# Two context units copied ahead of an exponential and of masked scores, in the second slot of the first duo

## The edit

In the second slot of the first duo of each batch, ACT takes the copies of the slot's units before the exponential of the pair t + 2 (t the first pair of the duo), where it took them after it. DVE takes the low parts of the same units before the masked scores of the fourth pair, where it took them after. The other duos keep their order, and TensorE's program is the same.

```diff
@@ -1315,8 +1315,11 @@
                             gap_on_scalar(nc, act, keep, 0)
                         units_hi(d, 0)
                         probs_out(2 * d + 1)
+                        if d == 0:
+                            units_hi(d, 1)
                         next_exponentials(2 * d)
-                        units_hi(d, 1)
+                        if d > 0:
+                            units_hi(d, 1)
                         next_exponentials(2 * d + 1)
                         units_hi(d, 2)
                     act.wait_ge(values_done, (b + 1) * NP + 2)
@@ -1438,8 +1441,11 @@
                         if beside:
                             beside(2 * d)
                         probs_out(2 * d + 1)
+                        if d == 0:
+                            units_rest(d, 1)
                         next_scores(2 * d + 1)
-                        units_rest(d, 1)
+                        if d > 0:
+                            units_rest(d, 1)
                         if d == 1 and former and former[-1] is AT_R:
                             centre(nc, dve, keep, half - 1)
                         if beside:
```

## What the kernel has to compute

```python
# x: 16 x 56 x 256, cond: 16 x 1500 x 256, H = 16 heads of 16
q = _w8a8_linear(x, wq, bq).reshape(B, N, H, D).transpose(0, 2, 1, 3)
k = (cond @ wk.T + bk).reshape(B, L, H, D).transpose(0, 2, 1, 3)
v = (cond @ wv.T + bv).reshape(B, L, H, D).transpose(0, 2, 1, 3)
scores = jnp.einsum('bhnd,bhld->bhnl', q, k) * inv_sqrt_d + mask[:, None]
attn = jax.nn.softmax(scores, axis=-1)
o = jnp.einsum('bhnl,bhld->bhnd', attn, v)
o = o.transpose(0, 2, 1, 3).reshape(B, N, C)
return _w8a8_linear(o, wo, bo)
```

## Where the time went without the edit

| what | value |
|---|---|
| median of 3 runs | 944.69 us (939.76 to 948.96) |
| the profiled execution's own time | 950.29 us |
| its span | 948.6 us |
| PE busy | 811.3 us (86%) |
| DVE busy | 569.8 us (60%) |
| ACT busy | 554.9 us (58%) |
| DVE L1381 waits for ACT L1270 | 41.1 us in 44 waits |
| PE and PEld L1118 wait for DVE L1381 | 21.2 and 27.9 us in 30 waits each |
| ACT L1279 waits for the DMA into k_stack | 28.9 us in 10 waits |

### Profiler output for the unedited kernel

The page is one execution under the profiler, slowest core; times in us unless marked ns, Lnnn a source line. Parts: engine busy times, 40 slices in busy tenths (PEclk is TensorE's granted clock), DMA queues, the critical chain, the costliest instruction groups (busy, mean ns, idle before and its releaser), DMA issues. The chain is left out here.

```text
span 948.6 us, 19297 instructions
## 1 busy us (share of the span) xinstructions
PE 811.3 (86%) x7771; PEld 680.6 (72%) x7771; DVE 569.8 (60%) x1090; ACT 554.9 (58%) x945; POOL 71.1 (7%) x84
## 2 busy tenths in 40 slices
PE   4945689989998999999999999999999989957855
PEld 3533478777877787778787878788788878745644
DVE  3795465645664566556656675666566646745746
ACT  2613156756675667666767676676667756733323
POOL 1021000000000000000000000000000000061633
PEclk8965799999999999999999999999999999977979
DMA  6009566675758575757576766676667664561231
GB/s 179 13 19 273 142 144 172 148 183 116 182 127 181 120 181 133 183 126 178 137 170 154 159 165 147 161 160 166 147 160 161 165 128 96 116 186 31 69 107 39
DMA packets 70279, 133.34 MB, mean 141 GB/s; under 512 B 24112, under 2 KB 53464, under 8 KB 70104
## 3 DMA queue, kind: packets, MB, share of 16 engines
q1 hardware_dynamic: 66016, 123.39, 54.8%
q0 software_dynamic: 2048, 7.34, 2.8%
q10 hardware_dynamic: 2128, 1.38, 0.5%
HBM read 52.59 MB, written 5.57 MB: 61 GB/s over the span
## 5 line engine op out<-in xcount | busy, mean ns | idle before, releaser
L1296 ACT ACTIVATE probsT<-ps_T 125x448 f32<-125x448 f32 x376 | 191.4, 544 | 170.4 <-PE ps_T L1168 154.5
L1398 DVE CUSTOM_DVE_ANT_0 scores<-ps_scores,mask_sb 112x1500 f32<-112x1500 f32 x128 | 219.7, 1717 | 76.5 <-PE ps_scores L1146 63.3
L1168 PE MATMUL ps_T<-ident,scores 112*128 112x112 f32 (+1 forms) x1536 | 196.3, 264 | 32.6 <-ACT probsT L1296 21.6
L1168 PEld LDWEIGHTS ps_T<-ident,scores 112*128 112x128 f32 (+1 forms) x1536 | 173.9, 147 | 60.2 <-ACT probsT L1296 30.4
L1284 ACT ACTIVATE scores<-scores,shift 112x1500 f32<-112x1500 f32 x128 | 197.2, 1542 | 2.8 <-issue 2.1
L1126 PE MATMUL ps_proj<-room,wkvT 128*128 128x500 f32 x576 | 164.0, 423 | 4.1 <-DVE room L1381 3.3
L1134 PE MATMUL ps_proj<-wkvT,room 128*125 128x256 f32 x1152 | 158.6, 287 | 7.3 <-DVE v_sb L1376 7.2
L1134 PEld LDWEIGHTS ps_proj<-wkvT,room 128*125 128x125 f32 x1152 | 145.3, 187 | 16.2 <-DVE v_sb L1376 7.4
L1385 DVE SCALAR_TENSOR_TENSOR room<-ps_proj,xbk,room 128x500 fp32r<-128x500 f32 x96 | 70.8, 738 | 117.3 <-ACT room L1279 117.2
L1126 PEld LDWEIGHTS ps_proj<-room,wkvT 128*128 128x128 f32 x576 | 107.5, 200 | 27.1 <-issue 5.0
L1146 PE MATMUL ps_scores<-k_stack,q_stack 96*112 96x500 f32 x384 | 118.3, 417 | 5.4 <-DVE shift L1398 5.4
(11 more groups left out here) (257 smaller groups left out, 572.5 us busy)
## 6 DMA issues: line engine op xcount, KB each, us to landing
k_stack<-room SPq DMA_DIRECT2D x384, 187.5 KB, 4.1
ctx_rows<-in_ctx SPq DMA_DIRECT2D x48, 500.0 KB
mask_sb<-in_mask_BxSxS_ff SPq DMA_DIRECT2D x32, 328.1 KB
q_stack<-q_hi SPq DMA_DIRECT2D x32, 112.0 KB, 5.6
q_hi<-k_stack SPq DMA_DIRECT2D x4, 448.0 KB, 3.8
q_lo<-k_stack SPq DMA_DIRECT2D x4, 448.0 KB, 4.0
q_stack<-q_lo SPq DMA_DIRECT2D x16, 112.0 KB, 5.5
x_sb<-in_x SPq DMA_DIRECT2D x1, 896.0 KB, 6.6
```

Of the source, the lines that this page charges most:

```text
L1168: last = nc.tensor.transpose(ps_T[0:wide, (TB * t + k) % 2, j * PN:(j + 1) * PN], scores[:, t % 2, key:key + wide], keep["ident"][0:PN, 0:PN])
L1296: nc.scalar.activation(probsT[:, t % 2, k * TC:(k + 1) * TC], ps_T[0:LT, (TB * t + k) % 2, 0:TC * PN].rearrange("p (j n) -> p j n", j=TC), ...
L1398: nc.vector.tensor_tensor_reduce(out=split(scores[:, t % 2], NC), in0=ps_scores[0:PN, :, 0:LC], in1=split(mask_sb[:, a], NC), scale=-1.0, ...
```

## Timing with the edit

The kernel now needs 3.3% more time.

The changed kernel takes 975.51 us (median of 10 runs, 970.72 to 980.96) against 943.34 us (10 runs, 938.8 to 953.7): a ratio of 1.0334, with a 95% interval of 1.0293 to 1.0375. The loss is 32 us, nearly twice the 17 us of the sum.

The account below looks back on a forecast made before the run. No single engine is full; TensorE's first duo waits on a chain ending in ACT's copy of the context's third chunk. 15 batches x 1.15 us give 17 us more, so 960 us, 950 to 967 in 8 of 10 cases.

Parts of the forecast that it names:

- the 17 us of the sum: First duo, 15 batches with the slot filled: each about 1.15 us longer, 15 x 1.15 = 17 us in all.
- The masked scores start 2.3 us later, the exponential of the fourth pair 1.15 us later, and the copy of X20 behind it as much.: First duo: scores move from 321.18 to near 323.5 us, using up 1.17 us of slack; X20's copy 325.60 to about 326.75.
- The slip starts with DVE, where the masked scores now stand behind the low parts.: First duo on DVE: low parts take 1.26 us, end near 323.5 us, and only then the fourth pair's masked scores start.
- What TensorE gains on X20 and V00 is lost.: First duo: X20 may start about 1.2 us earlier, but copies of X20 and V wait for the fourth pair's exponential.
- The low part, the next transpose, the V copy and the duo after it follow by 1.15 us, so 15 x 1.15 = 17 us.: Behind X20's copy in the first duo: everything following slips about 1.15 us in each of 15 batches, 17 us in all.
- A little may be given back where ACT waits for the stacking transfers: Third and fourth duos: these transfers get more time beside the context loads, so a little of the 17 us may return.
- The forecast's other side: First duo: exponential doesn't hold X20's copy; about 18 us lower, near 927 us, or near 940; faster by over 1%: 0.06.

## Looking back

### Why the prediction was wrong

The main cause of the 32 us is TensorE's clock. The change acts in the first of the four duos of a batch, where TensorE makes two transposes of the context's third chunk, X20 and X21, with the value unit V00 between them. Before the change TensorE waited 1.20 us ahead of X20 and 0.22 us ahead of X21. With the change it no longer waits ahead of X20 and waits 2.77 us ahead of X21, and behind this wait the granted clock fell from 1.00 (2.4 GHz) to 0.50 (1.2 GHz) in all 15 batches that have the changed slot; before, it stayed at 1.00 there in all 15. With the idle time filled by a useless repeat of V00's matmuls, and all order delays left in place, the kernel took 947.27 us, 0.51% over the kernel before (940.86 us in those runs) instead of 3.34%.

Point by point:

- *The masked scores start 2.3 us later, the exponential of the fourth pair 1.15 us later, and the copy of X20 behind it as much.* Right. Measured from the start of the batch: 2.24, 1.11 and 1.12 us. In the next batch, where the layer-norm work is on DVE, the scores slipped by 1.32 us (forecast 1.37).
- *The slip starts with DVE, where the masked scores now stand behind the low parts.* Right. With the ACT half of the change alone the kernel took 942.08 us, as before. With the DVE half alone it took 999.37 us (one run).
- *What TensorE gains on X20 and V00 is lost.* Right as far as it goes, and here the step that failed begins. The work that moved forward left a longer hole behind it.
- *The low part, the next transpose, the V copy and the duo after it follow by 1.15 us, so 15 x 1.15 = 17 us.* This is the step that failed. The delay of X21 was 1.09 us, near the forecast. But the sum took the matmuls behind X21 at their old durations: it had no term for the clock. In a batch with an R unit (which finishes an older batch's result), the stretch from the first transposes of the batch to the second transposes of the second duo grew by 4.1 us (16.5 to 20.6): 1.1 by the order and 3.0 by the clock. In a batch without one, the same stretch grew by 2.7 us (14.8 to 17.5), 1.1 and 1.6. The other term, 17 us by the order, did not come about in full either. With the gap filled and X21 as late as in the changed kernel, the whole loss was 0.51%, some 5 us. Batches with an R unit, where the clock held, kept 1.0 us of the delay (46.7 us against 45.7); the seven between them were no longer than before (44.5 us on average against 47.1).
- *A little may be given back where ACT waits for the stacking transfers (which fill k_stack).* Right in kind. Behind the first changed slot ACT's waits for them fell from 28.9 to 9.2 us. In the kernel before, TensorE stood still for 1.5 to 4.2 us behind such a wait in six batches without an R unit, and behind five of these waits a K unit (six matmuls that make keys) took 2.6 to 2.9 us instead of 1.6; the changed kernel has no such wait of TensorE. The time from one copy into outT, which ends a batch, to the next shows the balance. The seven batches with an R unit took 45.7 us each before and 49.7 after. The seven between them took 47.1 us on average before and 46.1 after, although each has the longer first duo. The size of this gain is not firm: six of the seven became 0.6 to 3.1 us shorter and one 2.8 us longer, the one that had no wait of TensorE before, and in the kernel with the ACT half alone, as fast as the kernel before, they took 45.7 us on average.

The sum again, from the two profiled executions: 27.9 us more in the seven batches with an R unit, 7.0 us less in the seven between them, and 2.7 us more in the first batch make 23.6 us. A further 1.8 us in the last batch and 1.1 us in the tail, where the changed slot is empty, bring it to 26.5 us. The remaining 3.7 us of the 30.2 us between the spans stand ahead of the first slot that was changed. These last three, 6.6 us, lie where no order differs; I count them as scatter between executions.

The forecast's other side was a kernel faster by the 1.2 us that TensorE would keep in each batch, 18 us in all, if the exponential did not hold the copy of X20. It did not come, and on the condition that the forecast named: the copy of X20 does stand behind the exponential. With that copy moved ahead of it the first duo did get shorter (the wait ahead of X21 was 0.50 us), yet the kernel took 962.9 us (4 runs), 2.3% over the kernel before, as ACT then waited 54.5 us for the stacking transfers. So even this remedy on ACT did not bring those 18 us.

The Trainium skill has a rule that bears on this: "TensorE: Matmul & The Clock Gate", section "HAM oscillation — how this bites in real kernels", describes a kernel in which TensorE waits between bursts of matmuls and starts each new burst at 1.2 GHz, so that the penalty comes back with each round. This trace agrees in kind, with a clock that fell to 0.50 behind the wait in 15 of 15 batches, though in six of the eight batches without an R unit the four matmuls of X21 still took their old 0.65 us. Its example waits for DMA, and the one here for a copy behind an exponential, with 2.77 us of idle time.

### What to carry to other kernels

Where a change delays one link of a chain and lets the work ahead of it run sooner, look at what becomes of TensorE's idle time as well as at its sum: short waits that give way to one longer wait can cost the clock, and the matmuls behind it then took 1.7 to 1.8 times as long here (1.79 to 3.12 us, 0.94 to 1.70 us). Price that as a term of its own, from matmuls of the same trace at the low clock. The trace of the kernel before had them: a K unit took 2.77 us where TensorE had stood still for 1.74 us shortly before, and 1.59 us elsewhere. And ask what the transfers will do when a stage gets shorter or longer: of two stages in turn, one can take back what the other wins, or absorb what the other loses.

### What the runs showed of the hardware

- Matmuls that nobody needs made the kernel faster: some 1.4 us more of TensorE work in each of 15 batches (3.09 us for V00 instead of 1.67) took it from 3.34% over the kernel before to 0.51%.
- Whether the clock falls behind a wait is not settled by the length of that wait. Ahead of X21, waits of 2.77 us were followed by the slow clock in 15 of 15 batches (the changed kernel), but waits of 2.82 us, behind one of 1.21 us ahead of X20, in 14 of 15 (the DVE half alone, one run; in the second batch the clock stayed at 1.00 for 12 us behind it). Waits of 1.35 us were followed by it in 2 of 15 (the gap filled), pairs of waits of 0.27 and 1.15 us or 1.19 and 0.24 us in 1 of 15 (the ACT half alone), and pairs of 1.20 and 0.22 us in none (the kernel before). No run kept the sum of the idle time and changed only how it is split, so which of the two counts stays open.
- The same 2.77 us cost more in the batches with an R unit than in the others: 3.0 against 1.6 us in the stretches of two batches, and 2.9 against 1.6 us when whole batches of the changed kernel are compared with those of the kernel with the gap filled. Where there is an R unit, the four X21 matmuls already took 1.09 or 1.10 us in six of seven batches; elsewhere they still took 0.65 us in six of eight, so the clock fell later there. Why, the runs don't settle.
